# Four buffers for the leaf rows, their loads unrolled and asked for four turns ahead

## The chip, the cores and the metric

The kernel runs on one core of a Trainium2 chip. Its time is that of one execution on the device, in microseconds (us). Each engine (TensorE, VectorE or DVE, ScalarE or ACT, GpSimd or POOL, SyncE or SP) works through its own list of instructions, and waits on semaphores where it needs another one's work. SP, ACT and POOL also send DMA transfers.

## The reference

The input x is 8 batches of 512 tokens of 128 numbers. It is normalised over its last axis, and two branches are added to it:

```python
xn = layernorm(x)
x + attn(xn, ...) + ffn(xn, ...)
# attn: 8 heads of 16, second order Taylor features, out = q (k^T v) / (q sum(k)), times w_out
# ffn:
xm = (xn - mean) / sqrt(std + 1e-5)
q, k, v = fff(xm, q tree), fff(xm, k tree), fff(xm, v tree)          # relu in the leaf
y = xm + softmax(q k^T / sqrt(128)) v
result = y + fff(y, f tree)                                           # exact gelu in the leaf
# fff, for every token by itself:
node = 0
for _ in range(8):
    node = 2 * node + 1 + (dot(x, nw[node]) + nb[node] > 0)
leaf = node - 255                                                     # one of 256
return act(x @ w1[leaf] + b1[leaf]) @ w2[leaf] + b2[leaf]             # 128 -> 16 -> 128
```

## The kernel before

Each tree's token routing is resolved in two steps. The five upper levels give one of 32 groups per token. POOL then scatters the 4096 normalised token rows, by indirect DMA, into a DRAM array `slots` of one tree, sorted by group, with every group padded to whole tiles of 128 rows: 63 tiles (32 + 31). A tile belongs to one group, so the group's 8 leaves are worked densely for it and the three lower levels mask all but one.

The leaf work goes through the 63 tiles in **trios** of three, 21 to a tree. The q, k and v trees follow each other without a break, 63 trios; I number them 0 to 62 through the three trees. For a trio the steps are:

- SP loads its 384 rows of 128 floats, 192 KB, from `slots` into a buffer `rows` (`load`, L370).
- TensorE transposes the three tiles (`leaf_rows_t`, L1439 to L1447), ACT copies them back out of PSUM (L1107).
- TensorE multiplies by the group's first weights (`hidden`, L1462 and L1463), DVE masks (L850 to L859), TensorE transposes again (L1475, L1478), ACT applies the activation (L1113), DVE spreads the leaf choice (L879).
- TensorE multiplies by the second weights (`result`, L1495 and L1496); ACT copies the result and stores it to `sorted_out` (L1121, L1125).

TensorE's order in `all_leaves` (L1504) staggers these: a **turn** holds `result` of trio k, `hidden` of trio k + 2 with the transposes of trio k + 3 between its matmuls, and the second transposes of trio k + 1. With two `rows` buffers, one for even and one for odd trios, SP asks for the load of trio n when the transposes of trio n - 2 are done (`rows_tr`, L372).

The weights of a tree lie in one of two arenas. SP loads those of q. While q's turns run, POOL scatters the last rows of the v tree and loads the biases and the weights of k (12 bias loads, L296 and L299, and 8 pieces of w1 and w2, L487), each piece after a store of q. When all stores of q have landed, POOL loads the biases and the weights of v into q's arena, with the gathers of q's result (L480) between the pieces.

After the v tree the results of q, k and v are gathered per batch for the softmax attention, then the last batches of the Taylor attention run. The **f tree** comes last. POOL scatters 258 floats per token into `slots_f`: the row y in the first half, the sum of all else and the token's number in the second. For the last two batches the halves go separately, the second (x) halves last (L555), because they need the Taylor attention's result. SP loads the row halves like before, and the second halves of a trio, the **base rows**, by `load_base` (L385), in the order written out at L409 to L416. DVE adds the base rows to the result (`add_base`, L870), and POOL scatters each of the three tiles to `out` (L562). The f tree has two result buffers, so DVE's sum of a trio waits until the outputs of two trios before have landed.

What the steps of the prediction touch: `load`, `load_rows`, `load_base` and the SP list behind them (L370 to L416), `leaf_rows_t` on TensorE, and on POOL the pieces at L487 and the scatters at L555 and L562.

Of the kernel before, what the change touches and what calls it, by code (L numbers as in the profile page):

```python
# [23 lines left out]
P = 128  # L24
D = 128
# [19 lines left out]
TRIO = 3  # L45
TRIOS = SLOT_TILES // TRIO
GPT = TRIO + 1
W_PIECES = 8
PARTS = 3
B2_LEN = LPG * GROUPS * D  # L50
BIAS_LEN = B2_LEN + GROUPS * COLS
TREES = 4
QKV = 3
# [17 lines left out]
def build(nc, x, w1, w2, bias, wroot, nbroot, turns, wqkv, gamma, wout, out):  # L71
    def sb(name, shape, dt=FP32):
        return nc.alloc_sbuf_tensor(name, shape, dt)

    def sem(name):
        return nc.alloc_semaphore(name)
# [16 lines left out]
    eye = sb("eye", [P, P])  # L93
# [115 lines left out]

    TRIO_COLS = TRIO * P  # L210
    bias_cols = TREES * BIAS_LEN // P
    rows = [sb(f"rows_{b}", [P, TRIO, D]) for b in range(2)]
    leaf_place = sb("leaf_place", [P, max(8 * TRIO_COLS, bias_cols + (PARTS * bias_cols + 1) // 2)])

    def leaf_buf(n):
# [24 lines left out]
    def bank(n, cols=512, banks=1):  # L240
        return psum[:, n * 512:n * 512 + (cols if banks == 1 else banks * 512)]
# [15 lines left out]
    two = {n: [sem(f"{n}_{b}") for b in range(2)] for n in (  # L257
        "x_in", "r_tr", "r_xT", "r_logit", "r_bits", "rank", "picked", "rank_f", "picked_f",
        "rows_in", "rows_tr", "rowsT", "hid_ready", "hid_masked", "hid_tr", "hidT", "leafT", "res_ready",
        "res_out", "stored", "q_staged", "k_in", "v_in", "base_in", "summed", "out_done")}  # L260
# [5 lines left out]
    def turn_of(r, it, k):  # L266

        return (r * TRIOS + k) % 2, (r * TRIOS + k) // 2 + it
# [74 lines left out]
    with nc.Block() as block:  # L343


        @block.sync
        def _(sp):
            for half in range(2):
                mine = slice(half * TILES // 2, (half + 1) * TILES // 2)
                sp.dma_start(x_all[:, mine, :], x.rearrange("(t p) d -> p t d", p=P)[:, mine, :]).then_inc(two["x_in"][half], 16)  # L350
            sp.dma_start(wroot_sb[:, :], wroot).then_inc(s["root_in"], 16)
            sp.dma_start(threshold[:, :], nbroot.broadcast_to([P, TREES * GROUPS])).then_inc(s["root_in"], 16)
            sp.dma_start(limit[:, :], nbroot.rearrange("o n -> n o")[0:NODES, :]).then_inc(s["root_in"], 16)
            sp.dma_start(turns_raw[:, :], turns).then_inc(s["root_in"], 16)
            sp.dma_start(wqkv_raw[:, :], wqkv).then_inc(s["attn_w_in"], 16)
            sp.dma_start(gamma_sb[:, :], gamma).then_inc(s["attn_w_in"], 16)
            sp.dma_start(wout_sb[:, :], wout).then_inc(s["attn_w_in"], 16)


            sp.wait_ge(two["x_in"][1], 16)  # L360
            sp.wait_ge(s["zeros_made"], 1)
            for r in range(QKV):
                clear_slots(sp, r)
            w1_v, w2_v, _, _ = weights(0)
            sp.wait_ge(s["dest_ready"], BATCH)
            sp.dma_start(w1_v, w1[0], max_dma_last_dim=8192).then_inc(w_in[0], 16)
            sp.wait_ge(s["t_q"], EARLY)
            sp.dma_start(w2_v, w2[0], max_dma_last_dim=8192).then_inc(w_in[0], 16)

            def load(r, it, k):  # L370
                b, turn = turn_of(r, it, k)
                sp.wait_ge(two["rows_tr"][b], turn)  # L372
                n = it * 2 + k
                src = (slots[r] if r < QKV else slots_f[:, 0:D]).rearrange("(n t p) d -> n p t d", p=P, t=TRIO)
                sp.dma_start(rows[b][:, :, :], src[n] if isinstance(n, int) else
                             src[bass.ds(n, 1), :, :, :].rearrange("a p t d -> p (a t) d")).then_inc(two["rows_in"][b], 16)

            def load_rows(r):
                sp.wait_ge(scattered[r], 16 * TILES)
                with sp.Fori(0, TRIOS // 2) as it:  # L380
                    load(r, it, 0)
                    load(r, it, 1)
                load(r, 0, TRIOS - 1)

            def load_base(n):  # L385
                b, _ = turn_of(QKV, 0, n)
                sp.wait_ge(two["base_in"][b], n // 2 * 16)
                src = slots_f[:, ROW:2 * ROW].rearrange("(n t p) d -> n p t d", p=P, t=TRIO)
                sp.dma_start(base_rows[:, n * TRIO:(n + 1) * TRIO, :], src[n]).then_inc(two["base_in"][b], 16)

            for r in range(QKV):
                load_rows(r)

            sp.wait_ge(s["q_in"], 16 * TILES)
            with sp.Fori(0, BATCH // 2) as it:
                for b in range(2):
                    sp.wait_ge(s["a_tr"], it * 2)
                    sp.dma_start(stage[b][:, :, :], q_all[:, bass.ds((it * 2 + b) * TPB, TPB), :]).then_inc(
                        two["q_staged"][b], 16)


            sp.wait_ge(s["a_logit"], BATCH)
            sp.wait_ge(s["a_z"], BATCH)
            sp.wait_ge(s["a_ykeep"], BATCH)
            w1_v, w2_v, _, _ = weights(QKV)
            sp.dma_start(w1_v, w1[QKV], max_dma_last_dim=8192).then_inc(w_in[QKV], 16)
            sp.dma_start(w2_v, w2[QKV], max_dma_last_dim=8192).then_inc(w_in[QKV], 16)
            load_biases(sp, QKV)
            sp.wait_ge(scattered[QKV], 16 * TILES)  # L409
            load(QKV, 0, 0)  # L410
            load(QKV, 0, 1)
            sp.wait_ge(s["based"], 16 * TPB * (BATCH - EARLY))
            for n in range(TRIOS):
                load_base(n)
                if n + 2 < TRIOS:
                    load(QKV, 0, n + 2)  # L416


        @block.gpsimd
        def _(pool):  # L420
# [62 lines left out]
            def load_piece(r, n):  # L483
                w1_v, w2_v, _, _ = weights(r)
                for to, src in ((w1_v, w1[r]), (w2_v, w2[r])):
                    cols = src.shape[1] // W_PIECES
                    pool.dma_start(to[:, n * cols:(n + 1) * cols], src[:, n * cols:(n + 1) * cols]).then_inc(w_in[r], 16)  # L487

            BESIDE = 3
            for t in range(TILES - BESIDE * W_PIECES):  # L490
                scatter(2, t)
            pool.wait_ge(s["t_added"], EARLY)
            load_biases(pool, 1)
            for n in range(W_PIECES):
                if n:
# [716 lines left out]
        def _(pe):  # L1212
            T = nc.tensor
# [225 lines left out]
            def leaf_rows_t(r, it, k, tiles=range(TRIO)):  # L1439
                b, turn = turn_of(r, it, k)  # L1440
                if 0 in tiles:
                    pe.wait_ge(two["rows_in"][b], 16 * (turn + 1))
                    pe.wait_ge(two["rowsT"][b], turn)
                for t in tiles:
                    last = T.transpose(bank(b)[:, t * P:(t + 1) * P], rows[b][:, t, :], eye[:, :])  # L1445
                if TRIO - 1 in tiles:
                    last.then_inc(two["rows_tr"][b], 1)  # L1447

# [246 lines left out]
```

## Time and profile before

| | |
|---|---|
| time, median of 3 runs | 651.22 us (647.44 to 661.85) |
| profiled execution | 649.66 us, its span 647.7 us |
| mean granted TensorE clock | 0.928 of 2.4 GHz |
| busy: TensorE matmul, DVE, POOL, ACT | 534.6, 402.8, 368.5, 271.7 us |
| q, k and v leaves | about 184 to 380 us |
| softmax attention and the rest of the Taylor attention | about 380 to 535 us |
| f leaves | about 535 to 637 us |
| moved by DMA | 99.38 MB, 153 GB/s over the span |

The page's fourth part follows the work that ended last back to its start and says which engine, transfer or line held each stretch. A wait list says for which work an engine stood still. A timeline lists instructions by start and duration. Busy shares alone tell little here, as the stretches have different limits.

### The profile page before, as it was taken

Reading aid. Unit: us, or ns where it says so; the run is one execution under the profiler, and the core shown is the slowest. Engines: PE = TensorE matmul, PEld = TensorE weight load, DVE = VectorE, ACT = ScalarE, POOL = GpSimd, SP = SyncE. Lnnn points to the kernel's source line nnn. Section 1 sums busy time; section 2 is a strip of 40 time slices with the busy share of each in tenths; the row PEclk is TensorE's granted clock in tenths of the full one; section 3 lists DMA queues with packets and bytes.
Section 4 is the critical chain, followed back from the end, with each engine's and each line's share of the span. In section 5 each row is a group of like instructions: output and inputs, shape, how many; then the busy total and the mean of one; then the engine's idle time right before and its main releaser. Section 6 shows DMA issues by size and latency. Waiting matters only on the chain.

```text
span 647.7 us, 14602 instructions
## 1 busy us (share of the span) xinstructions
PE 534.6 (83%) x4430; PEld 445.0 (69%) x4430; DVE 402.8 (62%) x1256; ACT 271.7 (42%) x684; POOL 368.5 (57%) x444
## 2 busy tenths in 40 slices
PE   0675999998977999889999969999968885877760
PEld 0344677766667999789999947888856554777750
DVE  5979299999344667456667634666687622656540
ACT  1252555564423555344555445565623332222210
POOL 8170007777778670887340027776395773577772
PEclk9896999999868999899999999999978896989975
DMA  7999035454528885899665531221036224444500
GB/s 237 376 362 248 3 88 131 136 136 168 228 93 219 271 269 163 208 282 264 175 179 146 156 98 53 86 83 45 14 141 237 102 73 128 132 122 134 143 8 0
DMA packets 99032, 99.38 MB, mean 153 GB/s; under 512 B 10229, under 2 KB 83474, under 8 KB 98176
## 3 DMA queue, kind: packets, MB, share of 16 engines
q1 hardware_dynamic: 51696, 46.96, 23.5%
q0 software_dynamic: 13776, 30.34, 15.3%
q10 hardware_dynamic: 33504, 21.31, 11.9%
q8 instruction: 39, 0.64, 0.4%
q14 instruction: 17, 0.14, 0.1%
HBM read 49.85 MB, written 48.63 MB: 152 GB/s over the span
## 4 chain that ended last, share of the span: by engine, by line
PE 63%; DMA 9%; DVE 8%; POOL 8%; issue 8%; ACT 3%; SPq 0%; ACTq 0%; POOLq 0%; DVEq 0%
PE psum L1463 10%; PE psum L1496 9%; DMA rows<-slots 6%; PE psum L1349 4%; PE psum L1445 4%; PE psum L1568 4%; PE psum L1548 4%; PE psum L1478 4%; POOL slots_f L545 3%; PE psum L1358 3%; DVE arena L326 2%; PE psum L1462 2%; PE psum L1495 2%; PE psum L1555 2%; PE psum L1332 2%
## 5 line engine op out<-in xcount | busy, mean ns | idle before, releaser
L469 POOL DMA_INDIRECT slots<-token_rows,dest x96 | 96.4, 1004 | 79.4 <-DVE dest L757 50.1
L1463 PE MATMUL psum<-arena,leaf_place 128*128 x504 | 118.1, 320 | 0.0
L1496 PE MATMUL psum<-arena,leaf_place 128*128 x504 | 114.9, 312 | 0.1
L480 POOL DMA_INDIRECT sort_then_gather<-sorted_out,dest x64 | 60.7, 949 | 69.6 <-DMA sorted_out<-leaf_place 47.3
L1445 PE MATMUL psum<-eye,rows 128*128 128x128 f32 x252 | 70.4, 287 | 16.3 <-DMA rows<-slots 8.4
L1463 PEld LDWEIGHTS psum<-arena,leaf_place 128*128 128x128 f32 x504 | 80.7, 202 | 3.7
L1496 PEld LDWEIGHTS psum<-arena,leaf_place 128*128 128x128 f32 x504 | 79.6, 199 | 4.1 <-issue 0.2
L562 POOL DMA_INDIRECT out<-leaf_place,arena x63 | 61.6, 978 | 34.4 <-issue 17.9
L326 DVE TENSOR_TENSOR arena<-arena 128x480 f32<-128x480 f32 (+14 forms) x210 | 72.3, 422 | 7.9 <-ACT arena L1039 7.8
L1113 ACT ACTIVATE leaf_place<-psum 128x384 f32<-128x384 f32 x84 | 41.2, 490 | 74.4 <-PE psum L1478 72.6
L1495 PE MATMUL psum<-arena,leafT 72*128 x252 | 57.1, 227 | 18.4 <-issue 14.2
L1478 PE MATMUL psum<-eye,leaf_place 128*128 128x128 f32 x252 | 70.3, 282 | 0.0
L850 DVE TENSOR_SCALAR low<-psum 128x21 bf16<-128x21 f32 x84 | 15.6, 186 | 71.6 <-PE psum L1463 71.4
L1462 PE MATMUL psum<-arena,hot 96*128 96x136 bf16 x252 | 58.4, 232 | 1.0 <-ACT leaf_place L1107 1.0
L1349 PEld LDWEIGHTS psum<-eye,arena 128*128 128x128 f32 (+1 forms) x320 | 36.6, 144 | 28.0 <-ACT arena L1050 12.2
L1349 PE MATMUL psum<-eye,arena 128*128 128x128 f32 (+1 forms) x320 | 48.1, 288 | 9.0 <-DVE arena L326 5.0
L1445 PEld LDWEIGHTS psum<-eye,rows 128*128 128x128 f32 x252 | 36.7, 147 | 18.8 <-DMA rows<-slots 10.1
L879 DVE TENSOR_TENSOR leafT<-psum,own_tile 72x384 bf16<-72x384 bf16 x84 | 46.4, 552 | 5.2 <-PE psum L1478 3.5
L859 DVE TENSOR_TENSOR leaf_place<-psum,leaf 128x384 f32<-128x384 f32 x84 | 46.8, 557 | 2.9
L1050 ACT COPY arena<-psum 128x512 f32<-128x512 f32 (+1 forms) x64 | 35.6, 592 | 20.6 <-PE psum L1349 20.5
L1106 ACT COPY hot<-group_hot 96x3 bf16 (+1 forms) x63 | 12.3, 196 | 71.5 <-PE psum L1445 70.6
L909 DVE TENSOR_REDUCE negmax<-psum 128x1 f32<-128x512 f32 x32 | 22.1, 691 | 31.7 <-PE psum L1548 31.6
(224 smaller groups left out, 1190.2 us busy)
## 6 DMA issues: line engine op xcount, KB each, us to landing
slots<-arena SPq DMA_DIRECT2D x3, 4032.0 KB, 25.7
rows<-slots SPq DMA_DIRECT2D x63, 192.0 KB
sorted_out<-leaf_place ACTq DMA_DIRECT2D x63, 192.0 KB
slots_f<-unused_row ACTq DMA_DIRECT2D x6, 1354.5 KB
arena<-in_w SPq DMA_DIRECT2D x2, 2176.0 KB, 9.3
arena<-in_w POOLq DMA_DIRECT2D x16, 272.0 KB
arena<-in_w SPq DMA_DIRECT2D x2, 2048.0 KB, 15.0
arena<-in_w POOLq DMA_DIRECT2D x16, 256.0 KB
```

The lines of the kernel that those rows point to most:

```text
L326: last = engine.tensor_tensor(of[:, :, at:at + n], of[:, :, 0:n], of[:, :, apart:DH], ALU.mult)
L469: pool.indirect_dma_start(slots[r], bass.IndirectOffsetOnAxis(ap=dest[:, t, r:r + 1], axis=0), xn_all[:, t, :], None).then_inc(scattered[r ...
L480: pool.indirect_dma_start(to, None, sorted_out[r], bass.IndirectOffsetOnAxis(ap=at[:, tile, r % QKV:r % QKV + 1], axis=0)).then_inc(done, 16)
L562: pool.indirect_dma_start(out, bass.IndirectOffsetOnAxis(ap=base_rows[:, n * TRIO + t, D:D + 1].bitcast(I32), axis=0), res[b][:, t, :], No ...
L859: V.tensor_tensor(hid[b], h[:, :, 0:HID].rearrange("p t (j l) -> p t j l", l=LW), leaf[:, :, :].unsqueeze(3).broadcast_to([P, TRIO, LPG, L ...
L1349: last = T.transpose(bank(1 + n % 2)[0:chunk.stop - chunk.start, t * P:(t + 1) * P], mine, eye[:, :])
L1445: last = T.transpose(bank(b)[:, t * P:(t + 1) * P], rows[b][:, t, :], eye[:, :])
L1462: T.matmul(to, hot[b][:, t:t + 1].broadcast_to([PARTS * GROUPS, P]), b1_v, start=True, stop=False)
L1463: last = T.matmul(to, rowsT[b][:, t * P:(t + 1) * P], w1_v[:, bass.ds(g * COLS, COLS)], start=False, stop=True)
L1478: last = T.transpose(bank(4)[:, t * P:(t + 1) * P], hid[b][:, t, :, :].rearrange("p j l -> p (j l)"), eye[:, :])
L1495: T.matmul(to, leafT[b][:, t, :], b2_v[:, bass.ds(g * D, D)], start=True, stop=False)
L1496: last = T.matmul(to, hidT[b][:, t * P:(t + 1) * P], w2_v[:, bass.ds(g * D, D)], start=False, stop=True)
```

## The change

The rows get four buffers. `load` takes the trio's number as a constant, and the loops over the trios of q, k and v on SP are written out. A load waits for two things: that the load two trios before has landed (the two share a semaphore), and that the transposes four trios before are done. In f the first four row loads stand ahead of the wait for the x halves, formerly the first two, and each later one stands four trios ahead of its base rows. TensorE reads the buffer of the trio's number modulo four.

```diff
+ROWS_AHEAD = 4
 ...
-    rows = [sb(f"rows_{b}", [P, TRIO, D]) for b in range(2)]
+    rows = [sb(f"rows_{b}", [P, TRIO, D]) for b in range(4)]
 ...
-            def load(r, it, k):
-                b, turn = turn_of(r, it, k)
-                sp.wait_ge(two["rows_tr"][b], turn)
-                n = it * 2 + k
+            def load(r, n):
+                b, turn = turn_of(r, 0, n)
+                if turn > 0:
+                    sp.wait_ge(two["rows_in"][b], turn * 16)
+                if turn > 1:
+                    sp.wait_ge(two["rows_tr"][b], turn - 1)
                 src = (slots[r] if r < QKV else slots_f[:, 0:D]).rearrange("(n t p) d -> n p t d", p=P, t=TRIO)
-                sp.dma_start(rows[b][:, :, :], src[n] if isinstance(n, int) else
-                             src[bass.ds(n, 1), :, :, :].rearrange("a p t d -> p (a t) d")).then_inc(two["rows_in"][b], 16)
+                sp.dma_start(rows[(r * TRIOS + n) % 4][:, :, :], src[n]).then_inc(two["rows_in"][b], 16)
 
             def load_rows(r):
                 sp.wait_ge(scattered[r], 16 * TILES)
-                with sp.Fori(0, TRIOS // 2) as it:
-                    load(r, it, 0)
-                    load(r, it, 1)
-                load(r, 0, TRIOS - 1)
+                for n in range(TRIOS):
+                    load(r, n)
 ...
-            load(QKV, 0, 0)
-            load(QKV, 0, 1)
+            for n in range(ROWS_AHEAD):
+                load(QKV, n)
             sp.wait_ge(s["based"], 16 * TPB * (BATCH - EARLY))
             for n in range(TRIOS):
                 load_base(n)
-                if n + 2 < TRIOS:
-                    load(QKV, 0, n + 2)
+                if n + ROWS_AHEAD < TRIOS:
+                    load(QKV, n + ROWS_AHEAD)
 ...
-                    last = T.transpose(bank(b)[:, t * P:(t + 1) * P], rows[b][:, t, :], eye[:, :])
+                    last = T.transpose(bank(b)[:, t * P:(t + 1) * P], rows[(r * TRIOS + it * 2 + k) % 4][:, t, :], eye[:, :])
```

On SP the list for the q tree was a loop of two loads and one load behind it (`rows_tr_0` counts the transposed even trios, `scattered_0` the rows that POOL scattered for q):

```order
L380 UNCONDITIONAL_BRANCH [waits scattered_0]
L375 ISA [waits rows_tr_0]
L375 DMA rows_0<-slots_0 128x3x128
L375 ISA [waits rows_tr_1]
L375 DMA rows_1<-slots_0 128x3x128
L380 REGISTER_ALU
L380 COMPARE_AND_BRANCH
```

It is now a list of 21 loads, of which these are the first eight (`rows_in_0` counts the landings of even trios):

```order
L378 DMA rows_0<-slots_0 128x3x128 [waits scattered_0]
L378 DMA rows_1<-slots_0 128x3x128
L378 DMA rows_2<-slots_0 128x3x128 [waits rows_in_0]
L378 DMA rows_3<-slots_0 128x3x128 [waits rows_in_1]
L378 DMA rows_0<-slots_0 128x3x128 [waits rows_tr_0,rows_in_0]
L378 DMA rows_1<-slots_0 128x3x128 [waits rows_tr_1,rows_in_1]
L378 DMA rows_2<-slots_0 128x3x128 [waits rows_tr_0,rows_in_0]
L378 DMA rows_3<-slots_0 128x3x128 [waits rows_tr_1,rows_in_1]
```

Four loads now come before the first wait for a transpose, and from the third on each waits for an earlier landing.

At the head of the f tree SP's list was (`based` counts the scattered x halves, the rows from `slots_f` into `arena_1` are base rows; trio 0 of f is an odd one in the count of both semaphores):

```order
L375 DMA rows_1<-slots_f 128x3x128 [waits rows_tr_1,scattered_3]
L375 DMA rows_0<-slots_f 128x3x128 [waits rows_tr_0]
L389 DMA arena_1<-slots_f 128x3x129 [waits base_in_1,based]
L375 DMA rows_1<-slots_f 128x3x128 [waits rows_tr_1]
L389 DMA arena_1<-slots_f 128x3x129 [waits base_in_0]
L375 DMA rows_0<-slots_f 128x3x128 [waits rows_tr_0]
```

and it is now:

```order
L378 DMA rows_3<-slots_f 128x3x128 [waits rows_tr_1,rows_in_1,scattered_3]
L378 DMA rows_0<-slots_f 128x3x128 [waits rows_tr_0,rows_in_0]
L378 DMA rows_1<-slots_f 128x3x128 [waits rows_tr_1,rows_in_1]
L378 DMA rows_2<-slots_f 128x3x128 [waits rows_tr_0,rows_in_0]
L389 DMA arena_1<-slots_f 128x3x129 [waits base_in_1,based]
L378 DMA rows_3<-slots_f 128x3x128 [waits rows_tr_1,rows_in_1]
L389 DMA arena_1<-slots_f 128x3x129 [waits base_in_0]
```

The loads of trios 2 and 3 moved ahead of the wait for `based`. TensorE, DVE, ACT and POOL have the same instructions in the same order as before.

## Rows read from the trace of the kernel before

**Rows 1.** The page's part 4, the chain that ended last, by line.
```profile
PE psum L1463 10%; PE psum L1496 9%; DMA rows<-slots 6%; PE psum L1349 4%; PE psum L1445 4%; PE psum L1568 4%; PE psum L1548 4%; PE psum L1478 4%; POOL slots_f L545 3%; PE psum L1358 3%; DVE arena L326 2%; PE psum L1462 2%; PE psum L1495 2%; PE psum L1555 2%; PE psum L1332 2%
```

**Rows 2.** The chain in order of time, its load pieces: start us, us, what.
```profile
195.83 7.72 DMA rows<-slots
...
259.81 6.88 DMA rows<-slots
266.73 0.33 PE psum L1445
...
268.14 6.56 DMA rows<-slots
...
276.16 4.65 DMA rows<-slots
...
285.02 6.04 DMA rows<-slots
...
542.72 2.63 DMA rows<-slots_f
```

**Rows 3.** Waits of TensorE and SP, q, k, v leaves: waiter <- releaser, us, times, longest.
```profile
PE psum L1445 <- DMA rows<-slots: 8.4, 5, 3.4
...
SPq L375 <- PE psum L1445: 146.1, 59, 10.1
```

**Rows 4.** Timeline of TensorE, first transposes of trios 2, 26, 45, 62: start, duration, instruction.
```profile
188.83 0.42 PE L1445 MATMUL psum<-eye,rows 128*128 128x128 f32 x1
...
261.20 0.27 PE L1445 MATMUL psum<-eye,rows 128*128 128x128 f32 x1
...
322.13 0.27 PE L1445 MATMUL psum<-eye,rows 128*128 128x128 f32 x1
...
369.45 0.27 PE L1445 MATMUL psum<-eye,rows 128*128 128x128 f32 x1
```

**Rows 5.** Windows: length, PE, PEld, DVE, ACT, POOL busy us, granted clock, DMA share, GB/s.
```profile
195.00:207.00 12.00, 8.65 (x64) 7.96 (x63) 5.04 (x20) 3.72 (x11) 10.48 (x17) 0.86 0.92 229
...
259.00:292.00 33.00, 27.96 (x230) 26.07 (x229) 17.37 (x63) 13.09 (x37) 28.12 (x40) 0.95 0.92 246
292.00:306.00 14.00, 13.97 (x126) 13.35 (x126) 9.61 (x35) 7.05 (x20) 11.26 (x14) 1.00 0.91 268
```

**Rows 6.** Timeline of POOL in the q, k and v leaves.
```profile
192.42 4.69 POOL L296 DMA_DIRECT2D arena<-bias_parts  x9
...
258.99 4.71 POOL L296 DMA_DIRECT2D arena<-bias_parts  x9 [15.10 <-DMA sorted_out<-leaf_place]
...
300.20 1.17 POOL L487 DMA_DIRECT2D arena<-in_w  x2
```

**Rows 7.** The page's part 6, bias loads: count, size, median us from issue to landing.
```profile
arena<-bias_parts POOLq DMA_DIRECT2D x27, 64.0 KB, 5.4
```

**Rows 8.** Timeline of TensorE, the first matmul that uses the v tree's weights.
```profile
316.06 0.23 PE L1462 MATMUL psum<-arena,hot 96*128 96x136 bf16 x1
```

**Rows 9.** Timeline of SP at the head of the f tree.
```profile
532.18 0.93 SPq L375 DMA_DIRECT2D rows<-slots_f  x2
542.28 0.39 SPq L389 DMA_DIRECT2D arena<-slots_f  x1
542.72 0.49 SPq L375 DMA_DIRECT2D rows<-slots_f  x1
```

**Rows 10.** Timeline of TensorE at the head of the f tree.
```profile
535.86 0.92 PE L1445 MATMUL psum<-eye,rows 128*128 128x128 f32 x6 [1.35 <-DMA rows<-slots_f]
...
545.39 0.47 PE L1445 MATMUL psum<-eye,rows 128*128 128x128 f32 x1 [5.66 <-DMA rows<-slots_f]
```

**Rows 11.** Timeline of DVE, the first sum of the f tree.
```profile
553.08 0.56 DVE L870 TENSOR_TENSOR leaf_place<-psum,arena 128x384 f32<-128x384 f32 x1 [0.59 <-PE psum L1496]
```

**Rows 12.** Timeline of POOL, the first of 63 output scatters.
```profile
554.45 1.00 POOL L562 DMA_INDIRECT out<-leaf_place,arena  x1 [13.50 <-DVE leaf_place L870]
```

**Rows 13.** Window of the f tree behind its first output, columns as in rows 5.
```profile
554.40:637.00 82.60, 59.49 (x457) 52.48 (x457) 44.04 (x145) 18.88 (x53) 61.63 (x63) 0.90 0.36 101
```

## The prediction

> **What bounds the kernel now.** I read the views in this order: the page's chain of work that ended last, the same chain in order of time, the waits of TensorE, its timeline by turns, and then POOL and SP around the stalls that these showed.
>
> The chain by lines [rows 1] is mostly matrix work of the four trees, but its third entry is a transfer, the load of leaf rows, with 6% of the span. In order of time [rows 2] this entry is a handful of pieces, one at 195.83 us and the rest between 259.81 and 291.06 us, each running from the ask of a load to its landing, 4.65 to 7.72 us. Two more rows of that group give the distance from a turn's first transpose to the ask which that turn releases: 266.73 to 268.14, 1.4 us.
>
> The waits [rows 3] give 8.4 us of idle matmul ahead of the transposes, without the pauses that show on weight loads and without the slower clock after a pause. So I count by turns, from the first transposes of trios 2, 26, 45 and 62, counted through the q, k and v trees [rows 4]. From 45 to 62 nothing waits for rows: 369.45 - 322.13 = 47.32 us for 17 turns, 2.784 us a turn. From 2 to 62 at that pace 60 turns would take 167.0 us; they take 180.6. So late rows, with the lowered clock behind each pause, cost at most 13.6 us: 72.37 - 24 x 2.784 = 5.5 us up to trio 26, and 60.93 - 19 x 2.784 = 8.0 us from there to trio 45 [rows 4].
>
> What these stretches have in common is POOL. Its nine bias loads for the next tree start at 192.42 and at 258.99 us [rows 6], just ahead of both stalls, and its weight pieces follow. In 195 to 207 and in 259 to 292 us the DMA engines are busy for 0.92 of the time, and the granted clock is 0.86 and 0.95, where 1.00 is the 2.4 GHz level and 0.5 the 1.2 GHz level [rows 5]. In 292 to 306, with the pieces still running at a DMA share of 0.91, TensorE works 13.97 of 14 us.
>
> The f tree is another case. SP asks for two row loads at 532.18, then waits until the late x halves are scattered, and sends the base rows of trio 0 at 542.28 and the rows of trio 2 only at 542.72 [rows 9]. TensorE, which began its f transposes at 535.86, stands still for 5.66 us until 545.39 [rows 10]. After that the tree is paced by POOL: 63 output scatters from 554.45 us [rows 12] to 637, 61.63 us of work [rows 13] with 62 gaps of 0.30 us, 80.2 of 82.6 us. The end follows the first of them.
>
> **The change part by part.** *Asked four turns ahead.* Before, a load is asked 1.4 us into turn n-2, so it has 2 x 2.784 - 1.4 = 4.2 us until turn n needs it; all the pieces from 195.83 to 285.02 us exceed that [rows 2]. Now the buffer is free four turns back: 4 x 2.784 - 1.4 = 9.7 us. The longest landing in the rows, 7.72 us, fits with 2.0 us to spare [rows 2].
>
> *A new wait on the landing of load n-2.* It allows two loads in flight. It can't make an ask later than before, because the old ask waited for the transposes of n-2, which waited for that landing. But it sets a pace: half a landing time per load. Over the four pieces from 259.81 on the mean landing is (6.88 + 6.56 + 4.65 + 6.04) / 4 = 6.03 us, so 3.02 us per load, 0.23 more than a turn; over the eight loads of trios 27 to 34 that uses 1.9 us of a reserve of 9.7 - 6.9 = 2.8 us. At the landing times of before the whole 8.0 us go. Two loads in flight may slow each other; those eight took 31.25 us, 3.9 us each, which is the other end: then none of the 8.0 goes. I take 6.5, near the first end, because of 292 to 306 us, where the same pieces ran beside full-speed turns [rows 5]. In the first stretch the late load is trio 6's; now it is asked 1.4 us after 188.83, before the biases start, so the 5.5 us go, with nothing as the other end if the loads behind it inherit the delay. Together 12.0 us, between 0 and 13.6.
>
> *The first four f loads ahead of the x halves.* The third load waits for the landing of the first, about 535.86, and lands 2.63 us after its ask like the one at 542.72 [rows 2], so at 538.5. TensorE reaches its transposes at 545.39 - 5.66 = 539.73: the wait of 5.66 us goes. What is late next is the base of trio 0, asked at 542.28 as before and landed near 544.9; DVE's first sum, now at 553.08 [rows 11], would be due at 547.4, so the base covers it by 2.5 us, and not more than 553.08 - 544.9 = 8.2 us could be won. The other end: the third and fourth loads run beside POOL's scatters and take the longest 7.72 us, landing at 543.6, which leaves 1.8 us. I take 5.7.
>
> *The unrolled loop and the waits on SP* cost nothing as long as SP stands waiting for transposes, 146.1 us in these trees [rows 3]; without that cover a load's issue would cost its 0.49 us [rows 9]. Behind SP's new waits stand only base rows. Base n now stands behind load n+3, formerly n+1; both wait for the transposes of trio n-1, and load n+1, whose landing is asked too, was sent turns earlier. The same bytes move. A faster TensorE also needs the v tree's weights earlier, and POOL can't send them before the q tree's last store: its pieces shift by the first 5.5 us, TensorE by 12.0. Now the last piece is sent at 301.4 us [rows 6] and lands, at the 5.4 us of the bias loads [rows 7], near 306.8; TensorE needs it at 316.06 [rows 8]. Of 9.3 us some 2.8 remain, so this stays hidden.
>
> **The sum.** The profiled execution took 649.66 us, 647.7 of it span, 1.6 us under the median of the three runs. 649.66 - 12.0 - 5.7 = 632.0 us.
>
> **The rivals.** *The DMA engines are the bound in 259 to 292 us.* More loads in flight then move no more bytes, and the 8.0 us stay: 649.66 - 5.5 - 5.7 = 638.5 us. For it: a share of 0.92 [rows 5]. Against it: rows need 196,608 bytes in 2.784 us, 71 GB/s, of 246 GB/s moved there, and 292 to 306 us moved 268 at full pace. Chance 0.18. The Trainium skill, page "DMA: Bandwidth & Descriptors", section "Issuing engines are not separate DMA queues", speaks against the change in this way: transfers from all issuing engines run on the same 16 DMA engines and interleave, so another queue or another load in flight buys no bandwidth; by that alone the sum is this rival's 638.5, and the share of 0.92 agrees with it. The same page's section "Queues, rings and completion order" says that each DMA engine serves the queues that have work in turn, packet by packet; by that the row queue as one of three would get an estimated 82 of 246 GB/s, more than it needs, the full 8.0 us would go, and the sum would be 630.5.
>
> *The f head gains little,* because rows beside the half-row scatters land late or the first sum waits for something after 542.28: 1.8 instead of 5.7, 635.9 us, or 637.7 with nothing. For it: POOL's pace decides from 554.45 on. Chance 0.08.
>
> *The v tree's weights come too late, and the kernel is slower.* The two extra loads in flight push POOL's pieces back, and TensorE stops before turn 42. It costs whatever exceeds the 2.8 us of slack; from 2.8 + 17.7 = 20.5 us on the kernel is slower than before. POOL's loading for v takes 42.4 us, from 258.99 to 301.4 [rows 6]; were it to take twice that, the kernel would need 632.0 + 42.4 - 2.8 = 671.6 us. Against it: the row bytes don't grow and are paced by the turns. Chance 0.04.
>
> **How the numbers follow.** My forecast has 0.70: 632.0 us, its own bounds 627.9 (13.6 and 8.2 won) to 637 (seven tenths of the 17.7 won). The range 626 to 643 takes in the first two rivals and the 1.6 us by which the median stands above the profile. Two per cent, about what a measurement of this kernel can tell from no change, is 13.0 us of the median, the line at 638.2. Faster: 0.66 of my 0.70, 0.06 of the first rival, which sits on the line, and 0.03 of the second, 0.75. Within 2%: 0.04, 0.12 and 0.05, 0.21. Slower: 0.04.
>
> **What would show it.** In the new profile the row loads should be gone from the chain before 380 us; trios 2 to 62 should take 167 to 170 us; the granted clock in 195 to 300 us should stay at 1.00. A TensorE wait for rows between 250 and 300 us means the first rival, a wait for weights near trio 42 the third. In f, TensorE should not stop between its first transposes and its first result, and POOL's first output should come some 17.7 us earlier than 554.45, still followed by 82 us of scatters. If that stretch grows instead, the f step is wrong.

## The result, and the profile after

The changed kernel takes 632.56 us, the median of four runs (631.1 to 634.25); the kernel before took 654.44 us beside it. The ratio is 0.972, with a 95% interval of 0.967 to 0.977: faster. It is taken over fast runs alone, so it is not the quotient of the two medians (0.967), of which that of the kernel before is raised by its slow runs. The profiled execution took 631.1 us (span 629.2, mean granted clock 0.937), which is 18.6 us less than the profiled one before.

The chain by line (the page's part 4), which answers to [rows 1]:

```profile
PE psum L1463 10%; PE psum L1496 9%; PE psum L1349 6%; PE psum L1568 4%; PE psum L1358 4%; DVE arena L327 4%; PE psum L1548 4%; PE psum L1445 4%; PE psum L1478 4%; DMA sorted_out<-leaf_place 3%; POOL out L562 3%; PE psum L1332 2%; PE psum L1462 2%; PE psum L1495 2%; PE psum L1555 2%
```

The row loads, third with 6% before, are gone. Another transfer has come in with 3%: `sorted_out<-leaf_place`, the store of a trio's result. In order of time, around the two stretches in which the row loads stood before [rows 2], the chain of the changed kernel reads:

```profile
193.62 0.48 ACT leaf_place L1121
194.28 6.03 DMA sorted_out<-leaf_place
200.39 0.49 ACT leaf_place L1121
201.04 5.32 DMA sorted_out<-leaf_place
206.44 0.49 ACT leaf_place L1121
...
257.44 6.47 DMA sorted_out<-leaf_place
263.93 0.49 ACT leaf_place L1121
...
265.26 0.48 ACT leaf_place L1107
265.78 0.23 PE psum L1462
```

Read it from the top: ACT copies a result (L1121) and sends its store, which takes 6.03 us; at its landing ACT copies the next result into the same buffer. The last three lines show why TensorE cares. ACT works in order, so the copy of the transposed rows (L1107), which `hidden` (L1462) needs, stands behind the result copy that waits. The timeline of ACT shows the same, start, duration and in brackets the idle time ahead:

```profile
263.93 0.48 ACT L1121 COPY leaf_place<-psum 128x384 f32<-128x384 f32 x1 [1.09 <-DMA sorted_out<-leaf_place]
```

The waits in 184 to 380 us, to be set beside [rows 3]:

```profile
ACT leaf_place L1121 <- DMA sorted_out<-leaf_place: 4.0, 6, 1.1
...
PEld psum L1462 <- ACT leaf_place L1107: 3.4, 6, 1.2
...
PE psum L1462 <- ACT leaf_place L1107: 2.0, 4, 1.0
```

```profile
SPq L376 <- PE psum L1445: 132.6, 56, 3.2
...
SPq L378 <- DMA rows<-slots: 3.1, 3, 1.4
```

TensorE has no wait for rows left. It has a smaller one behind ACT; in the kernel before, ACT's waits for stores were 0.6 us in one. SP still spends 132.6 us waiting for transposes, and its new wait for an earlier landing held it three times.

The first transposes of trios 2, 26, 45 and 62, as in [rows 4]:

```profile
185.12 0.27 PE L1445 MATMUL psum<-eye,rows 128*128 128x128 f32 x1
...
253.73 0.27 PE L1445 MATMUL psum<-eye,rows 128*128 128x128 f32 x1
...
308.28 0.27 PE L1445 MATMUL psum<-eye,rows 128*128 128x128 f32 x1
...
355.61 0.27 PE L1445 MATMUL psum<-eye,rows 128*128 128x128 f32 x1
```

Trios 2 to 62 take 170.5 us against 180.6. Below, **excess** means this time less 60 turns of 2.784 us: 13.6 us before, 3.5 after, of which 1.8 up to trio 26 and 1.7 up to 45. The windows (columns as in [rows 5]) show the rest:

```profile
193.00:207.00 14.00, 13.01 (x116) 12.23 (x114) 8.47 (x30) 6.80 (x18) 12.18 (x20) 1.00 0.93 247
256.00:266.00 10.00, 9.15 (x80) 8.38 (x80) 6.49 (x23) 4.80 (x14) 8.48 (x12) 1.00 0.97 250
266.00:292.00 26.00, 26.00 (x233) 25.00 (x233) 17.51 (x64) 13.40 (x38) 21.12 (x27) 1.00 0.96 298
```

From 266 to 292 us, beside POOL's weight pieces, TensorE is busy all of the time at the 2.4 GHz level, and the DMA engines move 298 GB/s. The stretch that answers to 259 to 292 us before begins with v's bias loads, here at 251.24 us; over the same length TensorE works 32.15 us, where it worked 27.96, and 265 GB/s are moved, where it was 246:

```profile
251.24:284.24 33.00, 32.15 (x287) 30.66 (x286) 21.51 (x80) 16.37 (x46) 28.12 (x40) 1.00 0.93 265
```

The head of the f tree, for SP, TensorE, DVE and POOL in turn, answers to [rows 9 to 12]:

```profile
519.49 3.96 SPq L378 DMA_DIRECT2D rows<-slots_f  x4
530.80 0.39 SPq L389 DMA_DIRECT2D arena<-slots_f  x1
...
524.49 1.54 PE L1445 MATMUL psum<-eye,rows 128*128 128x128 f32 x6 [0.78 <-DVE token_rows L795]
...
529.02 0.42 PE L1445 MATMUL psum<-eye,rows 128*128 128x128 f32 x1
...
535.69 0.56 DVE L870 TENSOR_TENSOR leaf_place<-psum,arena 128x384 f32<-128x384 f32 x1 [0.33 <-DMA arena<-slots_f]
...
537.05 1.00 POOL L562 DMA_INDIRECT out<-leaf_place,arena  x1 [7.60 <-DVE leaf_place L870]
```

All four row loads stand ahead of the base rows, the transposes of trio 2 no longer wait, and the first output is 12.56 us behind the first f transpose, 18.59 before. DVE's first sum waits 0.33 us for the base rows.

**Where the 18.6 us came from**, by differences of these rows and those of before: trios 2 to 62 gave 10.1 (180.6 - 170.5) and the f head 6.0 (18.59 - 12.56). Trio 2 starts 3.7 us earlier (188.83 - 185.12), the stretch from trio 62 to the first f transpose is 2.5 longer (168.9 against 166.4), and what follows the first output is 1.2 shorter. These last three need no cause in the change: a second profile of the kernel before, 651.54 us, has trio 2 at 185.98, 168.6 us in the middle, and an excess of 17.1. Against that profile the same terms are 13.7 for the trios, 5.1 for the f head, and 0.9, -0.2 and 1.1 for the rest, 20.4 in all.

### The profile page after: what moved, and what is told of

Same layout as the page of the kernel before. It is cut to its first block, busy times and chain, and to the rows that moved or that the text cites. A ratio compares the mean times of both kernels' runs of the same rounds, so it can differ in the third digit from the quotient of the medians.

```text
span 629.2 us, 14456 instructions
## 1 busy us (share of the span) xinstructions
PE 528.9 (84%) x4430; PEld 439.8 (70%) x4430; DVE 403.5 (64%) x1256; ACT 272.5 (43%) x684; POOL 369.3 (59%) x444
## 4 chain that ended last, share of the span: by engine, by line
PE 67%; DVE 10%; issue 8%; DMA 5%; ACT 4%; POOL 4%; ACTq 0%; SPq 0%; POOLq 0%; DVEq 0%
PE psum L1463 10%; PE psum L1496 9%; PE psum L1349 6%; PE psum L1568 4%; PE psum L1358 4%; DVE arena L327 4%; PE psum L1548 4%; PE psum L1445 4%; PE psum L1478 4%; DMA sorted_out<-leaf_place 3%; POOL out L562 3%; PE psum L1332 2%; PE psum L1462 2%; PE psum L1495 2%; PE psum L1555 2%
## 5 line engine op out<-in xcount | busy, mean ns | idle before, releaser
L1463 PE MATMUL psum<-arena,leaf_place 128*128 x504 | 115.8, 314 | 0.0
L1496 PE MATMUL psum<-arena,leaf_place 128*128 x504 | 113.1, 308 | 0.1
L1463 PEld LDWEIGHTS psum<-arena,leaf_place 128*128 128x128 f32 x504 | 78.8, 197 | 3.3
L1496 PEld LDWEIGHTS psum<-arena,leaf_place 128*128 128x128 f32 x504 | 78.0, 195 | 3.8 <-issue 0.2
L1445 PE MATMUL psum<-eye,rows 128*128 128x128 f32 x252 | 68.9, 281 | 1.6 <-DVE token_rows L795 1.6
L1462 PE MATMUL psum<-arena,hot 96*128 96x136 bf16 x252 | 57.6, 229 | 2.8 <-ACT leaf_place L1107 2.8
L1495 PEld LDWEIGHTS psum<-arena,leafT 72*128 72x128 bf16 x252 | 25.4, 101 | 22.7 <-issue 22.6
L1107 ACT COPY leaf_place<-psum 128x384 f32<-128x384 f32 x84 | 39.4, 469 | 0.0
```

The costliest lines, as they stand in the source:

```text
L1445: last = T.transpose(bank(b)[:, t * P:(t + 1) * P], rows[(r * TRIOS + it * 2 + k) % 4][:, t, :], eye[:, :])
L1462: T.matmul(to, hot[b][:, t:t + 1].broadcast_to([PARTS * GROUPS, P]), b1_v, start=True, stop=False)
L1463: last = T.matmul(to, rowsT[b][:, t * P:(t + 1) * P], w1_v[:, bass.ds(g * COLS, COLS)], start=False, stop=True)
L1495: T.matmul(to, leafT[b][:, t, :], b2_v[:, bass.ds(g * D, D)], start=True, stop=False)
L1496: last = T.matmul(to, hidT[b][:, t * P:(t + 1) * P], w2_v[:, bass.ds(g * D, D)], start=False, stop=True)
```

## The experiments

The theory at the start: both halves of the change gain, each by itself, and what is left of the excess is ACT's wait for stores. The rivals: the gain is one half's, or the DMA engines set the rest. Ratios are to the kernel before on the same chip. The two kernels themselves ran again beside the others.

> The kernel before, unchanged, profiled once more to see what differs between two executions of it. If the stretches outside the leaf trees are steady, start of the first trio and length of the stretch between the v tree and f agree with the first profile (186.1 us and 159.5 us) within 0.5 us, and the 2.5 us earlier start and the 2.8 us longer middle of the changed kernel need a cause in the change. If they move by 2 us or more by themselves, they need none. Trios 2 to 62 should take 180 to 181 us again.

> The changed kernel once more, for comparison on the same chip, and for the scatter of a profile: trios 2 to 62 at 170 to 172 us, TensorE without a wait for rows in q, k and v and at the head of f, time 2.5 to 3.2% under the kernel before.

Measured: the kernel before took 651.54 us with an excess of 17.1; its trios 2 to 62 took 184.2 us, more than I expected. The changed one had a ratio of 0.980 (0.974 to 0.986) in a second set of runs, a smaller gain than the 2.5% or more that I expected, and an excess of 4.0: 0.3 up to trio 26, 3.7 up to 45. So the gain was 2.8% in one set and 2.0% in the other, and the stretch in which the remaining stalls fall differed between the two profiles, while both were small. (Some expectations count a little differently, to trio 46 or with 16.6 us where I have 17.1; the measured figures all count as defined above.)

### The two halves apart

Only the leaves of q, k and v get the lead; f's rows are asked as before:

```diff
-            for n in range(ROWS_AHEAD):
+            for n in range(2):
 ...
-                if n + ROWS_AHEAD < TRIOS:
-                    load(QKV, n + ROWS_AHEAD)
+                if n + 2 < TRIOS:
+                    load(QKV, n + 2)
```

> The change without its f part: four buffers and the four-turn lead in the q, k and v trees, but in f only two row loads ahead of the x halves and each later one two trios ahead of its base rows, as before. Theory A (two separate gains: late rows in q, k, v, and the head of f): trios 2 to 62 take about 171 us as in the changed kernel, TensorE stands about 5.7 us again before the third trio of f, and the time is 5 to 8 us above the changed kernel's, near 639 us, some 2.4% under the kernel before. Rival B (most of the gain comes from the order at the head of f and the shift in q, k, v is chance): within 1% of the kernel before.

Only f gets it; in q, k and v a load waits for the transposes of the trio two before, as it did:

```diff
-                if turn > 1:
+                if r < QKV and turn > 0:
+                    sp.wait_ge(two["rows_tr"][b], turn)
+                elif turn > 1:
                     sp.wait_ge(two["rows_tr"][b], turn - 1)
```

> The change without its lead in the q, k and v trees: there each load again waits for the transposes of two trios before, with four buffers and the unrolled list kept; the f part is the changed one. Theory A: trios 2 to 62 take about 180 us as before, waits of TensorE for rows come back to some 8 us, the head of f stays short, and the time lies 9 to 12 us above the changed kernel's, near 643 us. Rival C (the unrolling of SP's loop or the buffers' number gives the gain, not the lead): trios 2 to 62 stay near 171 us and the time near 632 us.

Measured: the leaves alone 641.97 us, ratio 0.984 (0.979 to 0.990), excess 3.9; f alone 640.68 us, ratio 0.986 (0.978 to 0.993), excess 8.9. The stall that each leaves, first the f head of the leaves-only kernel (its third trio's transposes), then TensorE's waits for rows in q, k and v of the f-only kernel:

```profile
538.06 0.48 PE L1445 MATMUL psum<-eye,rows 128*128 128x128 f32 x1 [4.78 <-DMA rows<-slots_f]
```

```profile
PE psum L1447 <- DMA rows<-slots: 6.0, 7, 1.6
```

Each half takes away its own stall and leaves the other's. In f this repeats: from the first f transpose to the first output it takes 17.6 to 18.6 us in all six profiles with the old order of f, the leaves-only kernel's among them, and 12.6 us in both profiles of the changed kernel and in the f-only kernel's. The f-only kernel surprises: its lead in q, k and v is that of the kernel before, yet its excess is 8.9 and not 13.6 or more (I had expected trios 2 to 62 near 180 us; they took 176.0). What it has in common with the changed kernel there is the written-out loop, which was tried next by itself.

### The written-out loop alone

The kernel before, with its two buffers, and the loop over the trios replaced. It ran in two sets:

```diff
-                with sp.Fori(0, TRIOS // 2) as it:
-                    load(r, it, 0)
-                    load(r, it, 1)
-                load(r, 0, TRIOS - 1)
+                for n in range(TRIOS):
+                    load(r, 0, n)
```

> The kernel before with SP's loops over the trios written out and nothing else: two buffers, the old waits, the old order in f. Theory A (the lead does it): trios 2 to 62 take 180 to 184 us, within 0.5% of the kernel before. Rival C (the asks come earlier without the loop, which is the part that the f-only version won in q, k, v): trios 2 to 62 near 176 us, 0.7% or more under the kernel before.

> The kernel before with its row loads written out and nothing else, a second time. Theory (writing out costs and gives nothing, the lead makes the gain): ratio 0.997 to 1.003, TensorE still waits for rows in q, k and v, and the excess of trios 2 to 62 is 9 to 17 us, within what two profiles of the kernel before span (13.6 and 16.6) or not far below it. Rival (an earlier ask makes part of the gain): ratio 0.990 to 0.995, some 3 to 6 us, excess 7 to 10 us.

Measured: 647.8 us, ratio 0.9971 (0.9929 to 1.0012), excess 9.2; then 649.13 us, ratio 0.9972 (0.9941 to 1.0002), excess 7.6. By the trace SP's ask comes 0.30 us after the start of a trio's last transpose, 0.45 with the loop. TensorE still waits for rows (first set):

```profile
PE psum L1443 <- DMA rows<-slots: 7.1, 9, 1.7
```

The two views don't agree. Three profiles with a lead of two trios and a written-out loop have an excess of 7.6 to 9.2, two with the register loop 13.6 and 17.1, which would be some 7 us; the timed medians differ by 4.5 and 2.5 us, the ratios stand for 1.9 and 1.8 us, and both intervals hold no change. The profile of the second set is also of its fastest run, 641.42 us against the median of 649.13. A gain of 2 to 4 us is possible and not shown; one of 7 is not borne out by the times. The loop alone does not make the gain of the leaves: their interval, 0.979 to 0.990, lies below both of these.

### Three buffers in place of four

```diff
-ROWS_AHEAD = 4
+ROWS_AHEAD = 3
 ...
-                if turn > 1:
-                    sp.wait_ge(two["rows_tr"][b], turn - 1)
+                free = r * TRIOS + n - ROWS_AHEAD
+                if free >= 0:
+                    sp.wait_ge(two["rows_tr"][free % 2], free // 2 + 1)
```

(and the buffer's number modulo three)

> Three buffers and a lead of three turns, and three f loads ahead of the x halves. Theory A, by the lead: a load has 3 x 2.785 - 1.4 = 7.0 us until it is needed, the landings seen with four buffers go to some 8 us beside the bias loads, so at most one or two waits of about 1 us come back; trios 2 to 62 take 171 to 173 us, f as in the changed kernel, 632 to 635 us. Rival D (what counts is the number of loads sent before the bias loads start, one less here): the stretch beside the bias loads for v stalls again by 2.8 us or more, trios 2 to 62 take 174 us or more, 636 us or more.

Measured: 638.5 us, ratio 0.980 (0.972 to 0.987), excess 5.7. Its row of ACT's waits in q, k and v, and the fourth f trio's transposes:

```profile
ACT leaf_place L1122 <- DMA sorted_out<-leaf_place: 6.5, 6, 1.6
```

```profile
537.09 0.47 PE L1446 MATMUL psum<-eye,rows 128*128 128x128 f32 x1 [2.19 <-DMA rows<-slots_f]
```

In q, k and v three buffers end TensorE's waits for rows: the trace has none, and ACT's waits for stores are there already. The fourth buffer pays in f, where three ahead leave 2.19 us of stall, and four none. The first f output is 16.05 us behind the first f transpose, where four buffers have 12.56. By the times, three and four are not told apart: the ratio of 0.980 is that of the changed kernel's second set. So, by the traces, the lead needed is a matter of the place.

### What is behind the late transfers: v's bias loads

The kernel before and the changed one, each without the nine loads of the second biases that POOL sends for v, so that v's leaves compute with what stands in the arena from q. Each has one timed and profiled execution:

```diff
-        for t in range(TRIO):
+        for t in range(0 if r == 2 else TRIO):
 ...
-                    pe.wait_ge(b_in[r], 16 * (TRIO + 1) * PARTS)
+                    pe.wait_ge(b_in[r], 16 * (1 if r == 2 else TRIO + 1) * PARTS)
```

> The kernel before without the nine large bias loads of the v tree, so that the v tree computes with the second biases of q; all else unchanged. Theory A (these loads make the row loads late): of the excess over full pace, the 7.6 to 8.0 us of trios 26 to 46 fall to under 3 us, while the 5.7 to 9.0 us of trios 2 to 26, beside the bias loads of k, stay. Rival F (the weight pieces and gathers do it): trios 26 to 46 keep 6 us or more.

> The changed kernel without the nine loads of the second biases of v's tree (the v leaves then use stale biases). Theory (these loads hold up the stores that ScalarE waits for in the second stretch): trios 26 to 46 have an excess under 1 us (1.6 and 3.6 before) and ScalarE has no wait for a store over 0.3 us at 256 to 266 us; trios 2 to 26 keep theirs (0.8 to 2.3 us). Rival (the stores are late by themselves): both stretches unchanged, waits of about 1 us at 256 to 266 us stay.

Measured, on two buffers: 643.93 us; the excess from trio 26 to 45 falls to 2.9 (8.0 and 7.7 in the two profiles with the loads), that up to trio 26, where k's bias loads still run, is 5.0. The window of [rows 5] with the stall, without the loads:

```profile
259.00:292.00 33.00, 31.84 (x280) 29.97 (x279) 21.19 (x78) 15.89 (x45) 26.61 (x33) 1.00 0.96 280
```

Where TensorE worked 27.96 of 33 us (28.71 in the second profile) it now works 31.84, and more bytes move (280 GB/s), not fewer. The row loads that the chain holds between 259 and 292 us take 4.61 to 5.06 us, where they took 4.65 to 7.73 in the two profiles with the loads; that is still more than the 4.2 us which two buffers leave, and TensorE still waits. So in this one execution the bias loads are a part of what made the rows late, not all of it. On four buffers: 635.87 us; the two windows, the first beside k's bias loads, the second where v's would have been:

```profile
193.00:207.00 14.00, 11.88 (x100) 11.17 (x98) 7.96 (x29) 5.82 (x16) 12.18 (x20) 0.94 0.94 231
256.00:266.00 10.00, 10.00 (x91) 9.57 (x91) 6.60 (x26) 5.07 (x16) 8.18 (x10) 1.00 0.96 275
```

In the second TensorE no longer pauses, and the excess from trio 26 to 45 is 0.9. In the first a store takes 7.17 us by the chain, ACT waits up to 2.2 us, and the excess up to trio 26 is 3.8, above the band that I gave. This fits the theory and does not show it. The leaves-only kernel has the same leaves of q, k and v with all the bias loads, v's from 254.80 us, and does not pause in that window either:

```profile
256.00:266.00 10.00, 10.00 (x92) 9.56 (x90) 7.28 (x26) 5.24 (x15) 9.09 (x16) 1.00 0.88 235
```

Its excess from trio 26 to 45 is 1.4, and ACT's longest wait for a store between 250 and 310 us is 0.3 us. So whether v's bias loads make the stores late stays open. The time of this one execution shows no gain: besides the large stall in the first stretch, trio 62 to the first f transpose took 171.0 us, 2.1 more than in the changed kernel's profile.

### Four result buffers

To take away the new wait, the stores of q, k and v get four buffers and four semaphores. For this ACT's loop over the trios is written out, and POOL counts the stores on four semaphores:

```diff
-                act.wait_ge(two["stored"][b], 16 * turn)
-                A.copy(res[b].rearrange("p t d -> p (t d)"), bank(6 + b, TRIO * D)).then_inc(two["res_out"][b], 1)
+                c, uses = (r * TRIOS + k) % 4, (r * TRIOS + k) // 4
+                if uses:
+                    act.wait_ge(stored[c], 16 * uses)
+                to = res[c] if isinstance(res[c], bass.AP) else res[c][:, :, :]
+                A.copy(to.rearrange("p t d -> p (t d)"), bank(6 + b, TRIO * D)).then_inc(two["res_out"][b], 1)
```

> The changed kernel with four result buffers in the q, k and v trees: ACT's copy of a trio's result waits for the store of four trios before instead of two, with a semaphore for each buffer; ACT's loop over these turns is written out. Theory A' (the 3.8 us by which trios 2 to 62 still exceed full pace come from ACT standing for a store to land, which holds back the copies of the transposed rows behind it): ACT's waits for stores go, trios 2 to 62 take 167.5 to 169 us instead of 171, and the time is 2 to 3 us under the changed kernel's. Rival E (the DMA engines are full there, and another wait, of rows or weights, takes its place): trios 2 to 62 stay at 170.5 us or more, the time within 1 us of the changed kernel's.

> Four result buffers and the written-out ScalarE loop again, beside the kernel with the loop alone on the same chip. Theory: ratio to the kernel before 0.960 to 0.970, trios 2 to 62 in 165.5 to 166.5 us, no wait of ScalarE for a store over 0.3 us. Rival (its first time was a chance of that profile and chip): excess of 3 us or more, ratio no better than 0.975.

And only ACT's loop written out, with two result buffers:

```diff
-                with act.Fori(0, TURNS) as it:
 ...
-                for k in range(2 * TURNS, TRIOS):
+                if r == QKV:
+                    with act.Fori(0, TURNS) as it:
 ...
+                for k in range(2 * TURNS if r == QKV else 0, TRIOS):
```

> The changed kernel with only ScalarE's leaf loop of q, k and v written out; still two result buffers. Theory (the four result buffers made the gain of the run before): ScalarE still waits for stores, some 3 to 4 us of it and longest about 1.1 us, trios 2 to 62 take 169 to 171 us (the excess over the quiet turn stays 3 to 4.5 us, and 60 turns that are 0.03 us shorter give 1.8 us), time 1 to 3 us under the changed kernel. Rival (writing the loop out made the gain): trios 2 to 62 take about 166 us, and the time is within 1 us of that of four result buffers.

Measured: four result buffers 628.41 us, ratio 0.965 (0.960 to 0.971), where the changed kernel in the same set had 0.980 (0.974 to 0.986), so it beats both kernels; in the second set 629.26 us, 0.970 (0.964 to 0.975). Trios 2 to 62 take 165.60 and 165.62 us. The loop alone: 632.02 us, 0.971 (0.968 to 0.974), and 169.55 us. The turn is 2.755 us in all three, 0.029 less than with the loop, 1.7 us over 60. ACT's waits for stores with the loop alone, over twice the 3 to 4 us that I expected:

```profile
ACT leaf_place L1121 <- DMA sorted_out<-leaf_place: 8.7, 10, 1.9
```

With four buffers there are none, and TensorE is busy throughout (second set):

```profile
193.00:207.00 14.00, 14.00 (x130) 13.65 (x129) 9.81 (x36) 7.14 (x20) 12.18 (x20) 1.00 0.95 223
256.00:266.00 10.00, 10.00 (x93) 9.75 (x92) 6.96 (x24) 5.14 (x14) 8.17 (x11) 1.00 1.04 309
```

So the stores' buffers give 3.9 us of trios 2 to 62 in the traces (169.55 - 165.62). The times are 2.8 us apart and their intervals overlap; that part rests on the trace. It also shows that no limit of the DMA engines stood behind the rest: the same stretch, with all loads in it, runs at the pace of a quiet one. (The DMA share of 1.04 says that this column does not end at 1.)

## Why the prediction came out as it did, point by point

**The row loads** left the chain, and the mechanism is as told: asked four trios ahead, they land before they are needed, beside the same bias loads and weight pieces. The leaves alone, and the three buffers, show it. The granted clock in 195 to 300 us was 1.00, as I gave, and 0.98 in the second profile, where 256 to 266 us had 0.85.

**The term of 12.0 us for q, k and v** was too large for the profile it was worked out from: 10.1 us, and trios 2 to 62 take 170.5 where I gave 167 to 170. The step that failed is the one that asked what is late next, which I put for f and not for the leaves. The budget stood in the rows: a result copy comes every second turn, 2 x 2.784 = 5.57 us, into the same buffer; its store starts 0.66 us behind the copy's start (193.62 to 194.28), which leaves 4.9 us. Stores of 6.03, 5.32 and 6.47 us exceed it, and at full pace TensorE feels that through ACT. As I read it, late rows had hidden this, since slow turns give a store more time; that part is argued. By stretch I gave 5.5 and 6.5; it was 3.8 (5.6 - 1.8) and 6.3 (8.0 - 1.7) in this profile, so the miss lies up to trio 26, where I took the whole of the excess to go. Against the second profile of the kernel before, the term is 13.7: the size of the stalls before differs by 3.5 us between two executions, and a term from one of them is no surer than that.

**The new wait on SP** for the landing two trios before set no pace: three waits of 3.1 us in all, no wait of TensorE. My bound from half a landing time, 1.9 us of the reserve used, was enough.

**The written-out loop "costs nothing"** is open on the side of a gain: its ask comes 0.15 us earlier, and 2 to 4 of the us which I gave to the lead may be the loop's.

**The term of 5.7 us for the f head** measured 6.0, or 5.1 against the second profile. The 5.66 us stall went whole, as the transposes at 529.02 show. What I put as cover, the base rows landing 2.5 us ahead of DVE's first sum, was off: asked at 530.80, they were what the sum waited for, by 0.33 us. The sum started at 535.69, 4.9 us after the ask, where I had taken 2.6 for the landing (542.28 to 544.9). The f head has no reserve left there.

**The rivals.** "The DMA engines are the bound" falls: TensorE worked 26.00 of 26 us while 298 GB/s moved. What the prediction drew for this rival, that another load in flight buys no bandwidth, did not hold: in the 33 us from the start of v's bias loads 265 GB/s moved where it was 246, at nearly the same share (0.93 and 0.92). By the arbitration rule of the Trainium skill, page "DMA: Bandwidth & Descriptors", section "Queues, rings and completion order", the row queue would get its turn whatever the others hold; the trace agrees as far as the rows go, with no wait for them at a DMA share of 0.96; single stores still took 5.3 to 6.5 us. "The f head gains little" falls with the 6.0 us, and "v's weights come too late" with the trace: the last weight piece is issued by 293.6 us (a row of POOL at 292.43 with 1.16 us), TensorE uses the v weights from 302.32 us and does not wait. That leaves 8.7 us for the landing, 3.3 more than the bias loads' 5.4 us [rows 7]; I had given 2.8.

**The sum** of 632.0 us is near the time of 632.56, since the short gain in q, k and v (-1.9) stands against 0.3 more in f and 2.4 us from the start, the middle and the end (3.7 - 2.5 + 1.2), which vary by themselves, and the profiled execution was the fastest of the four, 1.5 us under their median. That closeness is in part luck.

## What to carry to other kernels

When a prefetch takes away a late load, look at once for the next transfer with the same depth: here the stores had two buffers too, and an in-order engine that waits for a store holds back everything else it does, the copies that TensorE needs included. Compare each buffer's period, less copy and issue, with the transfer times in the crowded stretch of the profile, not with the quiet ones. The Trainium skill, page "Trainium Kernel Development and Optimization", section "Best Practices", advises double buffering to overlap transfers with work; here two buffers were too few for the rows beside POOL's loads and at times for the stores, three ended the waits for rows in q, k and v, and the head of f needed four.

## What the runs showed of the hardware

Nine loads of 64 KB each, sent together by POOL, were a part of what made SP's row loads of 192 KB late in the kernel before, though the DMA engines could move more: without them, in one execution, the same window moved 280 GB/s in place of 246, and TensorE worked 31.84 of 33 us in place of 27.96. Why these loads do so was not tried. An ask that SP makes with constants came 0.15 us earlier in the median than one from a loop with a register (0.30 and 0.45 us), and ACT's written-out loop shortened each turn by 0.029 us (2.755 and 2.784).

The granted clock at the head of the q tree was not the same from run to run. In 181 to 186 us it was 0.50 in both profiles of the kernel before and 1.00 in both of the changed kernel, but 0.50 also in the leaves-only kernel and in one of the two runs with four result buffers. From the first transpose to that of trio 2 it took 4.53 us in the profile of the kernel before (188.83 - 184.30) and 2.94 in that of the changed one (185.12 - 182.18). So 1.6 of the 3.7 us by which trio 2 starts earlier go with the clock and are not shown to be the change's.

The granted clock at the head of the f tree was not the same either, from run to run of one kernel. These windows (columns as in [rows 5]) are of the two runs with four result buffers, first set and then second:

```profile
512.00:518.00 6.00, 3.06 (x19) 2.29 (x16) 1.99 (x4) 0.58 (x1) 4.63 (x5) 0.76 0.26 63
518.00:522.00 4.00, 2.96 (x14) 2.30 (x12) 0.69 (x1) 0.85 (x4) 2.45 (x4) 0.50 0.80 231
```

```profile
512.00:518.00 6.00, 3.32 (x28) 1.53 (x20) 2.43 (x5) 0.37 (x1) 4.58 (x5) 1.00 0.25 62
518.00:522.00 4.00, 2.38 (x17) 1.94 (x18) 0.69 (x1) 1.25 (x5) 2.43 (x4) 1.00 0.80 225
```

TensorE pauses about as much in both (3.06 and 3.32 of 6 us busy), then the clock falls to the 1.2 GHz level in one and stays at 2.4 GHz in the other. The first output came 11.90 us behind the first f transpose in the one (532.04 - 520.14) and 10.57 in the other (530.78 - 520.21). So an f head is compared to about 1.3 us, no closer.
